# The output projection's bias: 64 matmuls with a row of ones, or one addition per row tile

**Trace summary.** One profiled execution on the slowest core, in us unless ns is written; L12 is line 12 of the kernel. 1 busy time (PEld: TensorE's weight loads), 2 busy tenths in 40 slices (PEclk: granted clock), 3 DMA queues, 4 the chain that ended last, 5 costly groups with the idle time before them and its releaser, 6 DMA issues.

```text
span 3526.0 us, 42096 instructions; the slowest of 8 cores (3509.0 to 3526.0 us)
## 1 busy us (share of the span) xinstructions
PE 3409.1 (97%) x17184; PEld 1603.2 (45%) x17184; DVE 1410.9 (40%) x1341; ACT 517.0 (15%) x779; POOL 113.2 (3%) x217
## 2 busy tenths in 40 slices
PE   6989999999999999999999999999989999889997
PEld 5654444444444444444444444444434444334443
DVE  2233235535777677767777776110101101210112
ACT  2332221111111111111111111100000000100001
POOL 2000000000000000000000000000000000000000
PEclk9999999999999999999999999999999999989999
DMA  9411246433444544455545553472252225842235
GB/s 159 83 43 43 55 120 199 164 127 78 126 126 126 126 126 126 126 127 129 132 129 132 131 131 99 93 206 55 47 185 79 77 72 174 281 137 77 72 120 179
DMA packets 158508, 424.46 MB, mean 120 GB/s; under 512 B 8432, under 2 KB 82288, under 8 KB 141680
## 3 DMA queue, kind: packets, MB, share of 16 engines
q1 hardware_dynamic: 125456, 276.97, 23.6%
q0 software_dynamic: 30560, 128.01, 19.8%
q10 hardware_dynamic: 2304, 16.78, 1.4%
HBM read 407.12 MB, written 109.05 MB: 146 GB/s over the span
## 4 chain that ended last, share of the span: by engine, by line
PE 93%; DMA 3%; ACT 1%; DVE 1%; issue 1%; another core or an unknown queue 1%; SPq 0%; POOL 0%; ACTq 0%; DVEq 0%; POOLq 0%
PE up L389 25%; PE up L398 25%; PE dps L422 24%; PE av L310 6%; PE av L326 3%; PE sc L326 3%; PE pja L260 2%; PE tps L371 2%; DMA w2h<-w2p 1%; PE tr L240 1%; PE sc L279 1%; DMA V<-xo 1%; PE pjs L263 1%; DVE Praw L472 0%
## 5 line engine op out<-in xcount | busy, mean ns | idle before, releaser
L422 PE MATMUL dps<-w2h,hgrp 128*128 128x512 bf16 x4096 | 891.6, 381 | 37.1 <-DMA w2h<-w2p 37.1
L389 PE MATMUL up<-y1t,w1b 128*128 128x512 bf16 x4096 | 925.8, 379 | 1.5 <-ACT y1t L695 1.5
L398 PE MATMUL up<-y1t,w3b 128*128 128x512 bf16 x4096 | 925.8, 379 | 0.0
L422 PEld LDWEIGHTS dps<-w2h,hgrp 128*128 128x128 bf16 x4096 | 402.3, 98 | 526.3 <-issue 47.8
L389 PEld LDWEIGHTS up<-y1t,w1b 128*128 128x128 bf16 x4096 | 400.7, 98 | 484.6 <-issue 1.8
L398 PEld LDWEIGHTS up<-y1t,w3b 128*128 128x128 bf16 x4096 | 400.8, 98 | 483.3
L595 DVE TENSOR_TENSOR hst<-silu,up 128x512 bf16<-128x512 bf16 x256 | 176.2, 688 | 799.5 <-PE up L398 796.6
L610 DVE TENSOR_TENSOR z<-dps,z 128x512 f32<-128x512 f32 x64 | 44.3, 691 | 816.7 <-PE dps L422 816.7
L736 ACT ACTIVATE silu<-up 128x512 bf16<-128x512 f32 x256 | 152.9, 597 | 1126.5 <-PE up L389 1126.5
L310 PE MATMUL av<-V,PT 128*128 128x512 bf16 x1088 | 243.7, 384 | 12.4 <-ACT ob L687 12.3
L581 DVE TENSOR_TENSOR ty<-tx 128x2048 f32<-128x2048 f32 x96 | 219.3, 2285 | 0.0
(11 more groups left out here) (81 smaller groups left out, 1298.5 us busy)
## 6 DMA issues: line engine op xcount, KB each, us to landing
w2h<-w2p SPq DMA_DIRECT2D x72, 1024.0 KB, 5.2
tx<-w2c SPq DMA_DIRECT2D x32, 2048.0 KB, 13.5
w1b<-w1tp POOLq DMA_DIRECT2D x64, 512.0 KB, 5.7
w3b<-w3tp POOLq DMA_DIRECT2D x64, 512.0 KB, 7.2
hid<-hst SPq DMA_DIRECT2D x64, 512.0 KB, 7.6
w2p<-tw SPq DMA_DIRECT2D x32, 1024.0 KB, 14.1
hgrp<-hid SPq DMA_DIRECT2D x32, 1024.0 KB, 12.0
V<-xo POOLq DMA_DIRECT2D x32, 512.0 KB, 60.4
```

Source lines behind the costliest of these rows:

```text
L389: mm = t.matmul(up[n % 2][:], w1b[hc % 3][:, k * 128:(k + 1) * 128], y1t[:, k, n * 512:(n + 1) * 512], start=(k == 0), stop=(k == 15), ski ...
L398: mm = t.matmul(up[2 + n % 2][:], w3b[hc % 3][:, k * 128:(k + 1) * 128], y1t[:, k, n * 512:(n + 1) * 512], start=(k == 0), stop=(k == 15), ...
L422: mm = t.matmul(dps[m][:], hgrp[2 * qb + h2 // 4][:, h2 % 4, m * 128:(m + 1) * 128], w2h[s % 3][:, :, h2, :], start=(qb == 0 and h2 == 0), ...
```

**Old kernel.**

- time, median of 3 runs: 3525.39 us (3522.77 to 3665.96)
- profiled execution's own time: 3527.58 us
- its span, slowest core: 3526.0 us (cores: 3509.0 to 3526.0)
- TensorE (PE) busy: 3409.1 us, 97%, 17184 matmuls
- VectorE (DVE) busy: 1410.9 us, 40%
- ScalarE (ACT) busy: 517.0 us, 15%
- GpSimd (POOL) busy: 113.2 us, 3%
- DMA: 424.46 MB, mean 120 GB/s

**Computes.**

```python
state  = einsum('blh,hr->blr', x, Ws)
action = einsum('blh,hr->blr', x, Wa)
q      = einsum('bir,bjr->bij', state, action) / 16      # then causal mask
out    = einsum('bij,bjh->bih', softmax(q), x)
x      = layernorm(x + einsum('bih,ho->bio', out, Wo.T) + bo)
hidden = fwht(silu(x @ W1.T) * (x @ W3.T))
x      = layernorm(x + hidden @ W2.T)
```

**Modification.** The bias comes as an array with a copy of the row for each of the 128 partitions, in float32, 1 MB instead of 8 KB. It is loaded into pages 16 and 17 once the last weighted sum is done. VectorE adds it to each residual tile before the tile's first piece, in one instruction over 2048 columns. The matmul with the row of ones, its bf16 bias row and the ones are gone. The third pair of up weights, which uses the same pages, is loaded after the last such addition.

```diff
--- before.py
+++ after.py
@@ -90,7 +90,7 @@
     d_ws = nc.dram_tensor("ws", [128, 16, R], F32, kind="ExternalInput").ap()
     d_wa = nc.dram_tensor("wa", [128, 16, R], F32, kind="ExternalInput").ap()
     d_wot = nc.dram_tensor("wot", [D, D], F32, kind="ExternalInput").ap()
-    d_bo = nc.dram_tensor("bo", [1, D], F32, kind="ExternalInput").ap()
+    d_bo = nc.dram_tensor("bo", [128, D], F32, kind="ExternalInput").ap()
     d_w1 = nc.dram_tensor("w1tp", [64, 128, 16 * 128], F32, kind="ExternalInput").ap()
     d_w3 = nc.dram_tensor("w3tp", [64, 128, 16 * 128], F32, kind="ExternalInput").ap()
     d_w2 = nc.dram_tensor("w2c", [NT, 128, 64, 64], F32, kind="ExternalInput").ap()
@@ -124,7 +124,6 @@
         h128_bf = at("h128_bf", [128, 128], BF16, CONST + 256)
         silu = [at(f"silu{i}", [128, 512], BF16, CONST + 512 + 1024 * i) for i in range(2)]
         mask_sb = at("mask_sb", [128, 256], F32, CONST + 512)
-        ones1 = at("ones1", [1, 128], BF16, CONST + 2560)
         sm = at("sm", [128, 3, 2], F32, CONST + 2816)
         bns = at("bns", [128, 8, 4, 6], F32, CONST + 2848)
         lnb = at("lnb", [128, 9, 8], F32, CONST + 3616)
@@ -147,7 +146,7 @@
                for k in range(16)]
         xr = [at(f"xr{i}", [128, D], F32, page((37, 39, 52)[i])) for i in range(3)]
         y1bf = [at(f"y1bf{i}", [128, D], BF16, page((41, 45)[i])) for i in range(2)]
-        bo_bf = at("bo_bf", [1, D], BF16, page(42))
+        bo_all = at("bo_all", [128, D], F32, page(16))
         z1 = [at(f"z1_{i}", [128, D], F32, page((43, 50)[i])) for i in range(2)]
 
         y1t = at("y1t", [128, 16, TQ], BF16, page(0))
@@ -183,7 +182,7 @@
             return S0.enter_context(nc.semaphore(name))
 
         l_ident, l_h128, l_bo, l_mask = (sem(f"l_{n}") for n in ("ident", "h128", "bo", "mask"))
-        ones_set = sem("ones_set")
+        xb_v = sem("xb_v")
         l_tx = [sem(f"l_tx{i}") for i in range(2)]
         bf_v, t_mm, t_a = sem("bf_v"), sem("t_mm"), sem("t_a")
         st_w2p = [sem(f"st_w2p{i}") for i in range(2)]
@@ -323,13 +322,9 @@
                     for k in range(16):
                         if r == 0 and n == 0:
                             t.wait_ge(l_wot[k], 16)
-                        t.matmul(wps[n][:], atr[(r + 1) % 3][:, k, :], wot[k][:, n * 512:(n + 1) * 512],
-                                 start=(k == 0), stop=False, skip_group_check=True)
-                    if r == 0 and n == 0:
-                        t.wait_ge(l_bo, 16)
-                        t.wait_ge(ones_set, 1)
-                    t.matmul(wps[n][:], ones1[:], bo_bf[:, n * 512:(n + 1) * 512],
-                             start=False, stop=True, skip_group_check=True).then_inc(wo_mm, 1)
+                        mm = t.matmul(wps[n][:], atr[(r + 1) % 3][:, k, :], wot[k][:, n * 512:(n + 1) * 512],
+                                      start=(k == 0), stop=(k == 15), skip_group_check=True)
+                    mm.then_inc(wo_mm, 1)
 
             def y_transposes(r):
                 t.wait_ge(y1_a, r + 1)
@@ -431,8 +426,6 @@
 
         @block.vector
         def _(v):
-            v.memset(ones1[:], 1.0).then_inc(ones_set, 1)
-
             def x_evict(i, h):
                 u = TR_X[i] + h
                 if u % 2 == 0:
@@ -533,6 +526,10 @@
                 if r >= 2:
                     v.wait_ge(y1_a, r - 1)
                     v.wait_ge(y1_v, r - 1)
+                if r == 0:
+                    v.wait_ge(l_bo, 16)
+                v.tensor_tensor(xr[i][:], xr[i][:], bo_all[:], ALU.add).then_inc(xb_v, 1)
+                v.wait_ge(xb_v, r + 1)
                 for n in range(4):
                     v.wait_ge(wo_mm, 4 * r + n + 1)
                     zp = z1[w][:, n * 512:(n + 1) * 512]
@@ -790,9 +787,6 @@
                 g.wait_ge(av_mm, 4 * q + 4)
                 wot_load(2 * (q - 8))
                 wot_load(2 * (q - 8) + 1)
-                if q == 12:
-                    g.wait_ge(exp_a, 12)
-                    g.dma_start(out=bo_bf[:], in_=d_bo).then_inc(l_bo, 16)
 
             def w_load(hc):
                 if hc >= 3:
@@ -806,14 +800,18 @@
             residual_load(1)
             g.wait_ge(sc_mm, SC_AT[16])
             residual_load(2)
+            g.wait_ge(av_mm, 64)
+            g.dma_start(out=bo_all[:], in_=d_bo).then_inc(l_bo, 16)
             for r in range(3, 16):
                 y1_stored(g, r - 3)
                 residual_load(r)
                 if r == 5:
                     g.wait_ge(av_mm, 64)
                     g.wait_ge(tr_mm, TR_O[15] + 2)
-                if 5 <= r < 8:
+                if 5 <= r < 7:
                     w_load(r - 5)
+            g.wait_ge(xb_v, 16)
+            w_load(2)
             for hc in range(3, 64):
                 w_load(hc)
 
@@ -961,7 +959,7 @@
             xp = xp[:, ::-1]
         in_maps.append({
             "xo": np.ascontiguousarray(xp).reshape(L, D),
-            "ws": wsp, "wa": wap, "wot": WoT, "bo": bo,
+            "ws": wsp, "wa": wap, "wot": WoT, "bo": np.ascontiguousarray(np.broadcast_to(bo, (128, D))),
             "w1tp": w1tp, "w3tp": w3tp, "w2c": w2c,
             "h128": H128, "ident": ident,
             "mask": mask_p[P],
```

**Forecast.** The prediction took TensorE to bound the stretch, with 93% of the chain of waits. From 3525.4 us it took 27 us for the bias matmuls and added 2.4 us for the first addition: about 3501 us, range 3495 to 3511.

**Effect.** The kernel now needs 0.53% less time.

| | before | after |
|---|---|---|
| time, median of 5 runs | 3522.77 us (3521.61 to 3665.96) | 3507.94 us (3500.28 to 4066.65) |
| ratio after to before | | 0.9947, 95% interval 0.993 to 0.9965 |
| profiled execution: its time, span | 3527.58 us, 3526.0 us | 3500.28 us, 3498.7 us |
| TensorE busy, matmuls | 3409.1 us, 17184 | 3378.3 us, 17120 |
| VectorE busy | 1410.9 us | 1444.5 us |

In two of the five runs after and one before, one die ran at a lower granted clock than the other throughout; the ratio leaves those out. Applied to 3522.77 us, the ratio makes 18.7 us less, with an interval of 12.3 to 24.7 us, so about 3504.1 us.

A forecast was written before the change was run, and what follows sets the result against it.

The forecast's parts named there:

- 27 us: Output projection, TensorE: removing 64 bias matmuls of about 0.42 us each saves 27 us, nearly all on the path.
- a pause of the array: Output projection, TensorE: a bias matmul costs about 0.42 us, above the 0.216 us pace, because the array also pauses before it.
- VectorE's waits swallow them: Output projection row tiles: waits before pieces two and three, 3.54 us shrinking to 2.7, hide each addition of about 2.4 us.
- the wait before the fourth piece: Output projection row tile, VectorE: this wait for TensorE is left whole, the addition fitting into the waits before it.
- The first addition costs 2.4 us: Start of second tile: TensorE already waits 1.09 us for VectorE's eviction, so the first tile's addition adds 2.4 us once.
- the prediction's two terms: Output projection: 27 us saved by removing the bias matmuls, 2.4 us added once by the first tile's addition.
- the gain should last to the end: Stages behind the output projection: TensorE paces everything there, so the gain should reach the end of the kernel.
- Two waits that the prediction ruled out: No wait for the 1 MB bias copy, needed some 15 us later; third up-weight pair has two hidden blocks to arrive.

**Why the prediction was right, and where it was off.**

**The main cause is the time TensorE spent on the 64 bias matmuls, 27.0 us.** The output projection took 263.9 us with them; without them, and with the addition of the first tile out of the way, it took 236.9 us on all eight cores: 27.0 / 64 = 0.42 us for each. The prediction had 27 us, from the distance of two bias matmuls in the trace. With the matmuls put back beside the additions the kernel took 1.001 times its earlier time (0.9997 to 1.0023), so nothing else that moved with the change brought the gain.

**Why a matmul of 0.216 us cost 0.42 us.** The prediction took the rest as a pause of the array. It is the one-row form that pays it: with the same 64 matmuls at full height, 128 rows, the stage took 250.8 us. So 236.9 + 13.9 us is the work of 64 matmuls at the common pace (64 x 0.216 = 13.8 us), and another 13.1 us was spent on their being one row high. In the trace before, the weight loader stood idle 0.42 us before each one-row load and 0.23 us after it; with full height the weight loads ran on. The Trainium skill, page TensorEngine Tiling (Array Packing), section Key Properties, says that changing the tiling mode drains TensorE; the two stage times agree with that, if one row puts the array into another mode; whether it does, no run here shows.

**15 of 16 additions are free.** The prediction said that VectorE's waits swallow them. Cut to one of 2048 columns, 0.15 us in place of 2.28, they left the stage at 237.2 us, where whole ones with the first moved forward gave 236.9 us. What VectorE gave for it can be read off: it waited for TensorE 83.7 us in the stage before, 53.6 us with additions of one column, and 23.5 us with whole ones. So 30 us of its waits went with the removed matmuls, and another 30 us with the additions. The prediction left the wait before the fourth piece whole; it too gave some, 2.39 us before and 1.96 in a tile after. That is the 0.42 us by which the piece is shorter, not the addition: with additions of one column that wait was 1.96 us as well. The Trainium skill, page VectorE: DVE Perf Modes, section The perf-mode tier table, lists an fp32 tensor_tensor over 2048 elements at 2293 ns and without a faster mode; the additions here took 2285 ns.

**The first addition costs 2.4 us, as said, and then something more.** TensorE's wait before the second tile grew from 1.09 to 3.56 us, and with the first addition moved forward the stage fell from 239.3 to 236.9 us. What the prediction did not have is the clock: on three of eight cores matmuls at 634 ns followed the long wait, and the stage took 241.0 to 242.7 us there. On the core with 242.7 us only half of the 3.3 us beyond 239.4 lies behind that wait; the first tile, behind a wait of 2.33 us for its load, was as slow there (8.75 us for 32 matmuls in place of 7.07, both times).

**The sum came out smaller than said, within its range.** 3501 us was predicted, 24.4 us less than the 3525.4 us it started from. The median was 3507.94 us; the ratio gives 18.7 us less (12.3 to 24.7), about 3504.1 us. The gain is thus 5.7 us short and the time only 3.1 us over, because the forecast started 2.6 us above the 3522.77 us that the kernel before took in the comparison. That part of the agreement is luck.

The output projection itself gave what the prediction's two terms make, 27 - 2.4 = 24.6 us, on the cores that kept their clock (263.9 to 239.3 us). What is open is the last step, that the gain should last to the end unchanged. By the means over the cores of the two profiled executions, the output projection gave 264.1 - 240.3 = 23.8 us; the up projections took the same; the stages before and after it took 2.4 and 1.0 us more, so the mean span fell by 20.4 us. The 2.4 us were lost before the bias copy and the additions begin: read in the same way, the last matmul of the weighted sums, which releases the copy, started at 482.3 us before and already at 484.9 us after. The kernel before with nothing changed but full-height bias matmuls, which has no additions, came to it at 484.2 us, so the difference looks like that between one execution and another. The 1.0 us at the end is not explained: the three executions without bias matmuls have 942.9 to 943.6 us there and the three with them 942.0 to 942.3, but the cores of one execution differ by 7 to 12 us. What is left, up to the slowest core of each run, stays within the scatter of the runs: those of the changed kernel that the ratio counts lay between 3500.28 and 3507.94 us. That a part of it is the lowered clock is argued, not shown.

**Two waits that the prediction ruled out did not come.** On core 5 the bias copy was issued at 484.60 us, landed 6.5 us later and was used at 499.97. The up weights that had to wait for its pages were issued at 717.49 us, 6.7 us ahead of the first up projection, and the up projections took 1825.9 us in the mean over the cores, where they had taken 1825.8.

**What to carry to other kernels.**

On an engine that paces a stage, price an instruction by the distance between its neighbours with and without it, not by its work: a matmul with one row cost two full ones here. Work moved to an engine that waits is free only where it waits, so look at the first and last round on their own: the same addition cost nothing in 15 tiles, 2.4 us in the first, and nothing there either once it stood 9 us earlier in the stage, where VectorE was idle.

**What was not expected of the hardware.**

A wait of 3.56 us, longer by 2.5 us than before, cost more than itself on some cores: the granted clock behind it fell to the lower of its two levels, 1.2 GHz, and matmuls took 634 ns in place of 379. It happened on three of eight cores after the change, on all eight where the one-row matmuls were kept beside the additions (267.6 us at the least, where 263.9 + 2.4 makes 266.3), and behind none of the waits of 1.09 to 1.64 us there. Length alone does not settle it: on five cores the clock stayed up through the same wait. Nor does it for the first wait of the stage, for the attention tile's load: matmuls of 634 ns followed one of 2.50 us before the change, one of 2.33 us after it and one of 2.70 us with the one-row matmuls beside the additions, but not one of 2.53 us with additions of one column. What decides it stays open. Core 2 after the change, by stretches (from:to us, length, TensorE busy and matmuls, granted clock, DMA share, GB/s):

```profile
490.00:500.00 10.00, 7.44 (x47) 0.99 0.06 24
500.00:505.00 5.00, 4.00 (x10) 0.50 0.67 255
505.00:510.00 5.00, 5.00 (x21) 0.83 0.03 12
510.00:520.00 10.00, 10.00 (x59) 1.00 0.41 149
```

Before the wait this core ran 16 transposes and stood still; behind the wait the clock is at half for over 5 us, and its stage is 2.7 us longer than that of the cores that kept theirs.
